# Fp32 decoder on one core: earlier expert weights, a swapped copy and exponential, and filler matmuls

## The edit

A bf16 tile of ones is kept in SBUF, and matmuls of it, whose result nothing reads, are put ahead of TensorE's waits: 16 at the start of each norm that turns its output, one before each pair of tiles there, 8 before the weights of each linear projection, and 6 before those of an output projection. In the two cross attentions ScalarE now issues the copy of an earlier unit before the exponential of this one instead of after it. In the last sublayer the weights get three slots that live through all its stages; the first shared half and the first routed expert are loaded during the two norms, the second shared half during the routed stage. There the gate and up weights and the down weights have semaphores of their own and are each loaded when the product that last read their slot is done, TensorE computes an expert's down product before the next expert's up product, and the down product waits for the hidden rows piece by piece. The tile that holds the gathered rows doubles as the turned rows of the router.

```diff
+                pool.memset(c.idle[:], 1.0)
...
+def keep_going(c, pe, bank, n):
+        pe.matmul(bank, c.idle[:, 0:P], c.idle[:], start=True, stop=True)
 
...
                 def _(pe):
+                    keep_going(c, pe, unread[:], 16)
                     for pr in range(PAIRS):
                         pe.wait_ge(s["ready"], pr + 1)
                         if pr >= 4:
                             pe.wait_ge(s["copied"], pr - 3)
+                        keep_going(c, pe, unread[:], 1)
...
                     if pr == 0:
+                        keep_going(c, pe, out[:, 3, :], 6)
                         pe.wait_ge(s["w_in"], 16 * len(loads))
                         continue
...
             def _(pe):
+                keep_going(c, pe, ps[:, 7, :], 8)
                 pe.wait_ge(w_in, total)
...
             def _(pe):
+                keep_going(c, pe, ps[:, 3, :], 8)
                 pe.wait_ge(w_in, total)
...
+                        if n == 0 and held is None:
                             pe.wait_ge(s[f"w_in{j}"], (i + 1) * (16 * loads))
                         for m in range(MI):
                             q = u * MI + m
...
-                for e in range(E + 1):
-                    j = e % 2
-                    if e < E:
-                        if e >= 2:
-                            sp.wait_ge(s["xg"], e - 1)
-                        load_weights(sp, pieces(rows_in, xr, e, j), s[f"x_in{j}"])
-                        if e >= 2:
-                            sp.wait_ge(s["down"], e - 1)
-                        load_weights(sp, [(w1[:, j, 0], w_gate[e].rearrange("(k p) m -> p k m", p=P)),
-                                          (w1[:, j, 1], w_up[e].rearrange("(k p) m -> p k m", p=P)),
-                                          (w2[:, j], w_down[e].rearrange("(k p) m -> p k m", p=P))], s[f"w_in{j}"])
-                    if e >= 1:
-                        sp.wait_ge(s["er"], e)
-                        for sb, row in pieces(rows_out, er, e - 1, 1 - j):
-                            sp.dma_start(row, sb).then_inc(s[f"stored{1 - j}"], 16)
+                def bring_rows(e):
+                    load_weights(sp, pieces(rows_in, xr, e, e % 2), s[f"x_in{e % 2}"])
+
+                def bring_up(e):
+                    load_weights(sp, [(w1[e % 2][:, 0, 0], w_gate[e].rearrange("(k p) m -> p k m", p=P)),
+                                      (w1[e % 2][:, 0, 1], w_up[e].rearrange("(k p) m -> p k m", p=P))], s[f"up_in{e % 2}"])
+
+                def bring_down(e):
+                    load_weights(sp, [(w2[e % 2][:, 0], w_down[e].rearrange("(k p) m -> p k m", p=P))], s[f"down_in{e % 2}"])
+
+                bring_rows(0)
+                bring_rows(1)
+                bring_up(1)
+                bring_down(1)
+                load_weights(sp, later, s["later_in"])
+                for e in range(E):
+                    if e + 2 < E:
+                        sp.wait_ge(s["xg"], e + 1)
+                        bring_rows(e + 2)
+                        sp.wait_ge(s["up"], (e + 1) * MI)
+                        bring_up(e + 2)
+                        sp.wait_ge(s["down"], e + 1)
+                        bring_down(e + 2)
+                    sp.wait_ge(s["er"], e + 1)
+                    for sb, row in pieces(rows_out, er, e, e % 2):
+                        sp.dma_start(row, sb).then_inc(s[f"stored{e % 2}"], 16)
+                sp.wait_ge(s["later_in"], 16 * len(later))
                 for j in range(2):
                     sp.wait_ge(s[f"stored{j}"], E // 2 * 16 * PIECES)
...
                     j = e % 2
-                    pe.wait_ge(s[f"w_in{j}"], (e // 2 + 1) * 48)
+                    if e >= 1:
+                        pe.wait_ge(s[f"up_in{j}"], (e + 1) // 2 * 32)
                     pe.wait_ge(s["xg"], e + 1)
                     for m in range(MI):
                         if e * MI + m >= 2:
                             pe.wait_ge(s["h"], e * MI + m - 1)
                         for g in range(2):
...
                         pe.wait_ge(s["er"], e)
-                    pe.wait_ge(s["h"], (e + 1) * MI)
+                        pe.wait_ge(s[f"down_in{j}"], (e + 1) // 2 * 16)
                     for q in range(SC):
                         for m in range(MI):
-                            last = pe.matmul(ps[0:CW[q], 6 + q // 2, (q % 2) * D:(q % 2 + 1) * D], hT[:, j, m, q * P:q * P + CW[q]],
-                                             w2[:, j, m, :], start=(m == 0), stop=(m == MI - 1))
+                            if q == 0:
+                                pe.wait_ge(s["h"], e * MI + m + 1)
+                            last = pe.matmul(ps[0:CW[q], 6 + q // 2, (q % 2) * D:(q % 2 + 1) * D], hT[:, m, q * P:q * P + CW[q]],
+                                             w2[j][:, 0, m, :], start=(m == 0), stop=(m == MI - 1))
                     last.then_inc(s["down"], 1)
 
 
                 turn(0)
-                up(0)
-                for e in range(1, E + 1):
-                    if e < E:
-                        turn(e)
-                        up(e)
-                    down(e - 1)
+                for e in range(E):
+                    up(e)
+                    if e + 1 < E:
+                        turn(e + 1)
+                    down(e)
 
             @block.scalar
...
-                            dve.wait_ge(s["sil"], e * MI + m + 1)
-                            if e >= 2 and m == 0:
-                                dve.wait_ge(s["down"], e - 1)
-                            dve.tensor_tensor(hT[:, e % 2, m, :], gated[:, m % 2, :], ps[:, 3 + 2 * (m % 2), 0:C], ALU.mult).then_inc(s["h"], 1)
-                    if e >= 1:
-                        store(e - 1)
+                for e in range(E):
+                    for m in range(MI):
+                        dve.wait_ge(s["sil"], e * MI + m + 1)
+                        if e >= 1 and m == 0:
+                            dve.wait_ge(s["down"], e)
+                        dve.tensor_tensor(hT[:, m, :], gated[:, m % 2, :], ps[:, 3 + 2 * (m % 2), 0:C], ALU.mult).then_inc(s["h"], 1)
+                    store(e)
 
...
                 for u in range(U + 2 * QT + 2):
+                    if LAG <= u < U + LAG:
+                        copy(u - LAG)
                     if u < U:
                         act.wait_ge(s["shift"], u + 1)
                         if u >= EB:
                             act.wait_ge(s["turned"], u - EB + 1)
                         act.activation(ex[:, u % EB, 0:W], sc[:, u % 3].rearrange("p h n -> p (h n)"), ACT.Exp,
                                        scale=DH ** -0.5).then_inc(s["exp"], 1)
-                    if LAG <= u < U + LAG:
-                        copy(u - LAG)
                     if u >= 3 * QT + 1 and u % QT == 1:
...
-    ctx, (wgt, wsel, idx, one, feat, got) = tile_ctx(c, [("l3f_wgt", [P, NT, E], F32), ("l3f_wsel", [P, NT, 2], F32), ("l3f_idx", [P, NT, 2], I32),
-                                                         ("l3f_one", [P, NT, 2], F32), ("l3f_feat", [P, NT, D], F32),
-                                                         ("l3f_got", [P, 2, NT, D], F32)])
+    half = d["l3f_sg"].shape[2]
+    W1, W2 = [P, 1, 2, KC, half], [P, 1, half // P, D]
+    assert d["l3f_g"].shape[2] == half
+    ctx, tiles = tile_ctx(c, [("l3f_wgt", [P, NT, E], F32), ("l3f_wsel", [P, NT, 2], F32), ("l3f_idx", [P, NT, 2], I32),
+                              ("l3f_one", [P, NT, 2], F32), ("l3f_got", [P, 2, NT, D], F32)]
+                          + [(f"l3f_w{g}_{j}", (W1, W2)[g - 1], F32) for j in range(3) for g in (1, 2)])
+    wgt, wsel, idx, one, got = tiles[0:5]
+    w1, w2 = tiles[5::2], tiles[6::2]
     rows_in, rows_out = c.rows_in, c.rows_out
...
+
+    def weights(slot, gate, up, down):
+        return [(w1[slot][:, 0, 0], gate.rearrange("(k p) m -> p k m", p=P)), (w1[slot][:, 0, 1], up.rearrange("(k p) m -> p k m", p=P)),
+                (w2[slot][:, 0], down.rearrange("(k p) m -> p k m", p=P))]
+
+    def shared(j):
+        return d["l3f_sg"][j], d["l3f_su"][j], d["l3f_sd"][j]
+
     with ctx:
-        fill(c, "l3f_ones", one[:], 1.0)
-        norm_transpose(c, "l3f_ln", c.x, dst_tok=feat, dst_T=c.xT)
-        with nc.sbuf_tensor("l3f_rT", [P, KC, N], F32) as rT:
-            norm_transpose(c, "l3f_rms", feat, dst_T=rT, eps=float(np.finfo(np.float32).eps), rms=True)
+        with nc.sbuf_tensor("l3f_feat", [P, NT, D], F32) as feat:
+            fill(c, "l3f_ones", one[:], 1.0)
+            norm_transpose(c, "l3f_ln", c.x, dst_tok=feat, dst_T=c.xT, ahead=weights(1, *shared(0)))
+            rT = got[:, 0].rearrange("p t d -> p (t d)").rearrange("p (k n) -> p k n", k=KC)
+            norm_transpose(c, "l3f_rms", feat, dst_T=rT, eps=float(np.finfo(np.float32).eps), rms=True,
+                           ahead=weights(0, d["l3f_g"][0], d["l3f_u"][0], d["l3f_d"][0]))
             route(c, "l3f_route", rT, d["l3f_r"], wgt, top=2, idx=idx, wsel=wsel, empty=rows_in)
 
```

(76 more changed lines are left out.)

## What the kernel has to compute

```python
x = x + _L2_xattn_ref(_layernorm(x), ctx_1024, ctx_1024, ...)   # 16 heads, scores clipped
x = x + _L3_xattn_ref(_layernorm(x), ctx_1024, ...)             # self and cross attention, gated
...
def _L3_ffn_ref(x, router_w, rg, ru, rd, sg, su, sd):           # 8 experts, top 2, capacity 320
    xg = xf[dispatch]
    gate = jax.nn.silu(jnp.einsum('ech,ehi->eci', xg, rg))
    up = jnp.einsum('ech,ehi->eci', xg, ru)
    eout = jnp.einsum('eci,eih->ech', gate * up, rd)
    ...
    shared = jax.nn.silu(x @ sg) * (x @ su) @ sd
    return shared + SCALE * routed.reshape(b, s, h)
```

## Where the time went without the edit

| | before |
|---|---|
| median of 3 runs, us | 7237.83 (7233.55 to 7242.99) |
| profiled execution, us | 7241.67 |
| its span, us | 7239.9 |
| TensorE busy | 5510.7 us, 76% |
| VectorE busy | 3642.3 us, 50% |
| ScalarE busy | 2190.5 us, 30% |
| GpSimd busy | 981.7 us, 14% |
| DMA | 104.17 MB, mean 14 GB/s |
| mean granted TensorE clock | 0.896 of full speed |

### Profiler output for the unedited kernel

One profiled execution on the slowest core, in us unless ns is written; L12 is line 12 of the kernel. 1 busy time (PEld: TensorE's weight loads), 2 busy tenths in 40 slices (PEclk: granted clock), 3 DMA queues, 4 the chain that ended last, 5 costly groups with the idle time before them and its releaser, 6 DMA issues. The chain is left out here.

```text
span 7239.9 us, 73744 instructions
## 1 busy us (share of the span) xinstructions
PE 5510.7 (76%) x25118; PEld 3301.1 (46%) x25118; DVE 3642.3 (50%) x5886; ACT 2190.5 (30%) x3174; POOL 981.7 (14%) x736
## 2 busy tenths in 40 slices
PE   6777777699877257746968778877787787769769
PEld 3333332266545133333646666666653233335545
DVE  5665568611334767954545565555545555551112
ACT  3544468522162121012222222222213544331101
POOL 2011000000100123423211111111101100121001
PEclk8999989899898589968979999999998999889889
DMA  0000000000000000000000000000000000000220
GB/s 33 7 7 3 5 5 0 12 18 17 20 5 8 21 15 13 0 11 31 0 6 5 5 5 4 5 5 5 5 12 12 4 4 4 7 21 26 102 90 18
DMA packets 72572, 104.17 MB, mean 14 GB/s; under 512 B 13542, under 2 KB 56122, under 8 KB 71544
## 3 DMA queue, kind: packets, MB, share of 16 engines
q1 hardware_dynamic: 69240, 96.68, 4.1%
q0 software_dynamic: 3072, 4.25, 0.2%
HBM read 93.51 MB, written 11.53 MB: 15 GB/s over the span
## 5 line engine op out<-in xcount | busy, mean ns | idle before, releaser
L658 DVE TENSOR_REDUCE l3x_s_negmax<-l3x_s_ps 128x1 f32<-128x1024 f32 x256 | 304.3, 1219 | 130.5 <-PE l3x_s_ps L463 130.4
L1064 PE MATMUL l0x_rho<-l0x_z,l0x_sel 128*77 128x512 f32 x616 | 303.5, 617 | 75.6 <-DVE l0x_z L1028 70.6
L658 DVE TENSOR_REDUCE l0a_negmax<-l0a_ps 128x1 f32<-128x1024 f32 x256 | 304.1, 1218 | 88.9 <-PE l0a_ps L463 87.5
L999 ACT ACTIVATE l0x_h<-l0x_feT,l0x_txb 128x1024 f32 x308 | 331.3, 1139 | 20.8 <-DVE l0x_z L1028 18.8
L628 ACT ACTIVATE l3x_s_pt<-l3x_s_ps 128x1024 f32<-128x1024 f32 x256 | 247.2, 1023 | 130.6 <-PE l3x_s_ps L523 130.1
L2677 PE MATMUL l3a_p_ps<-l3a_wsb,xT 128*128 128x512 f32 x512 | 243.7, 640 | 49.2 <-issue 41.2
L463 PE MATMUL l0a_ps<-l0a_part,l0a_qm 128*128 128x512 bf16 x512 | 169.9, 416 | 130.4 <-DVE l0a_negmax L658 77.4
L1382 DVE SCALAR_TENSOR_TENSOR x_res<-l0f_e_ps,l0f_wgt,x_res 128x256 f32<-128x256 f32 x128 | 61.9, 483 | 389.1 <-PE l0f_e_ps L1342 389.1
L463 PE MATMUL l3x_s_ps<-l3x_s_part,l3x_s_qm 128*128 128x512 bf16 x512 | 168.0, 412 | 114.2 <-DVE l3x_s_negmax L658 62.5
L1330 PE MATMUL l0f_e_ps<-xT,l0f_e_w 128*128 128x512 f32 x512 | 226.9, 598 | 10.5 <-DMA l0f_e_b<-in_l0f_b 10.5
L1342 PE MATMUL l0f_e_ps<-l0f_e_w,l0f_e_hT 128*128 128x256 f32 x1024 | 225.6, 379 | 0.0
(11 more groups left out here) (800 smaller groups left out, 12096.3 us busy)
## 6 DMA issues: line engine op xcount, KB each, us to landing
l0f_e_w<-in_l0f_W SPq DMA_DIRECT2D x16, 512.0 KB, 4.4
l3f_e_w<-in_l3f_g SPq DMA_DIRECT2D x8, 1024.0 KB, 6.1
l3f_e_w<-in_l3f_u SPq DMA_DIRECT2D x8, 1024.0 KB, 8.1
l3f_e_w<-in_l3f_d SPq DMA_DIRECT2D x8, 1024.0 KB, 11.1
l3a_wsb<-in_l3a_w SPq DMA_DIRECT2D x9, 512.0 KB, 3.4
l0a_w<-in_l0a_wqk SPq DMA_DIRECT2D x8, 512.0 KB, 3.3
x_res<-in_x SPq DMA_DIRECT2D x1, 2048.0 KB, 8.4
l1a_qkw_cs<-in_l1a_cs SPq DMA_DIRECT2D x2, 1024.0 KB, 8.1
```

The source lines that it names most:

```text
L658: dve.tensor_reduce(negmax[:, m // HC, m % HC, :], ps[:, bank:bank + 2, :], AX.XY, ALU.max, negate=True).then_inc(s["mx_done"], 1)
L999: last = act.activation(h[:, t % 2, k, :], feT[:, k, bass.ds(bi * S, S)], ACT.Tanh, bias=txb[:, k, bass.ds(bi * S2 + t, 1)])
L1064: last = pe.matmul(rho[0:S2, hf, :], sel[:, S2 - 1 - t:2 * S2 - 1 - t], z[:, t % 2, hf * 512:(hf + 1) * 512], start=(t == 0), stop=(t == S ...
```

## A guess before measuring

It took TensorE, starved by DMA, as the last sublayer's limit and a ring as the clipped cross attention's. 7238 - 112 - 25 - 53 - 5 - 15 = 7028 us; 6970 to 7085 for 8 in 10.

## Timing with the edit

Faster: a run takes 3.2% less time than it did.

The changed kernel takes 7007.29 us (median of 4 runs, 6999.82 to 7013.19) against 7236.1 us beside it: a ratio of 0.9682, 95% interval 0.9665 to 0.9699, so 229 us less. The profiled execution took 6999.82 us with a span of 6998.1.

The account below looks back on a forecast made before the run.

Parts of the forecast that it names:

- -112: Routed experts, last sublayer: loading each piece as its slot frees removes nearly all 97.6 us of DMA waits; net -112 us.
- The clock term: Routed experts: clock granted at 0.81, so 463 ns records should approach 379 ns; 43 us at best, say 27.
- allowance of 12 us for first rows and hand-overs: Routed experts: 12 us subtracted from the expected saving for first rows and hand-overs.
- The shared weights: Last sublayer's two shared halves, waiting 22.9 and 17.7 us: loading weights stages earlier saves 25 us, part being stage start.
- The ring in the clipped cross attention: Clipped cross attention: copy first makes the ring span three units, not two; 5.2 to 3.5 us per unit, -53 us.
- The unclipped cross attention: Unclipped cross attention: shares the edit of copy and exponential order, -5 us.
- The fillers: All stages: filler matmuls raise the clock from 0.50, one filler per pair costs some back; -15 us.
- a later start loses a microsecond or two: Stages with fillers: estimated that a later start of the clock loses only a microsecond or two.

## Afterwards

### Why the prediction was right

It forecast 7028 us, in a range of 6970 to 7085, and 7007 was measured.

**The main cause: the loads of the routed experts no longer end just when TensorE wants them.** The stage of eight routed experts went from 342.2 to 234.7 us, 107.5 of the 229. In it TensorE's idle time before the gate and up matmuls fell from 59.2 to 0.8 us and that before the row transposes from 38.4 to 5.0; before, all but 0.8 us of it was ended by DMA. That is 91.8 us of the 107.5. The prediction had -112, and put it down to loading each piece as its slot comes free. That reason was too narrow, for the 91.8 us have three parts.

The weights of the third to the eighth expert made up 49.9 us, 7.6 to 9.1 each. Before, an expert's three loads were issued only after the down product that freed their slot, and directly behind that product TensorE wanted them. With an expert's three loads again issued together behind the down product, but the new order of the products (down product before the next up product), the stage took 234.6 us; with the old order of the products, but the loads in pieces, it took 241.8; and in neither did a matmul wait for weights. What counts is the distance between the product that frees a slot and the one that reads it again: old order and whole loads left none, and either part restores about one expert's work (234.7/8 = 29 us), against 4.9 to 7.0 us in which 1 MB landed after the change.

The rows of these six experts made up 32.9 us, 5.3 to 5.8 each. Before, the one DMA queue issued them behind the store of an earlier expert's result, just before TensorE needed them. One expert of the kernel before (start, length, instruction, and in brackets the idle time before it):

```profile
6758.61 0.89 SPq L1452 DMA_DIRECT2D rows_out<-l3f_e_er  x2
6759.55 1.14 SPq L734 DMA_DIRECT2D l3f_e_xr<-rows_in  x2
...
6762.96 1.52 PE L1469 MATMUL l3f_e_ps<-ident,l3f_e_xr 128*128 128x128 f32 x6 [5.46 <-DMA l3f_e_xr<-rows_in]
...
6772.33 0.90 PE L1481 MATMUL l3f_e_ps<-l3f_e_xg,l3f_e_w 128*128 128x320 f32 x1 [7.84 <-DMA l3f_e_w<-in_l3f_d]
```

The change brings them two experts ahead. The first expert's weights made up 8.5 us, and now land during a norm. Both runs named above keep these two parts of the change: that they are worth 32.9 and 8.5 us is read from the waits in the trace, and was not shown by putting them back.

Two slots were there before as well: the Trainium skill (Trainium Kernel Development and Optimization, Best Practices) asks for double buffering to overlap DMA with compute, and by this case's trace that is not enough where the slot is freed too late, with some 83 of the 97.6 us waited from the third expert on, the first that needed a slot to be freed.

**The clock term was oversized.** The prediction expected that TensorE, no longer waiting, would also be granted a higher clock, worth 27 us. The granted clock was 0.81 in a stretch of the stage before and 1.00 after. The prediction took 463 ns, the mean of the 320-column records, and scaled a 512-column record to 379 ns for them. But their median was 432 ns before already:

```profile
L1481 PE MATMUL l3f_e_ps<-l3f_e_xg,l3f_e_w x512: 432/432/903, 6709.0 to 7017.6; 128*128 128x320 f32 x171
```

It is 433 after, so most of these matmuls had run at the full clock, and the mean fell only to 439. The records also overlap (512 of 463 ns would be 237 us, and lie in 152.7 us of busy time), so a difference of means times their number is no time. Busy time fell by 10.8 us there and by 3.8 in the transposes. The allowance of 12 us for first rows and hand-overs was too large as well (5.8 us of idle time are left), which made up for half of that, so the sum was only 4.5 us off. That closeness is in part luck.

**The shared weights: -25 forecast, 25 measured.** Without fillers the first shared half began 12.6 us sooner after the norm ahead of the router, and in every kernel the second began some 12 us sooner after the routed stage. Their 3 MB each land during the norms and the routed stage.

**The ring in the clipped cross attention: -53 forecast, 61 measured.** A unit went from 5.19 to 3.32 us where 3.5 was forecast. The copy of an older unit stood behind this unit's exponential on ScalarE; the next transposes wait for that copy, and the next scores stand behind the transposes on TensorE. So two units shared one pass of the whole chain. Putting the copy first lets three share it. With the old order and the transposes two units further behind, a unit still took 5.06 us: distance in units doesn't open a ring that closes through the order of one engine's program.

**The unclipped cross attention: -5 forecast, about -12 measured.** Its unit went from 3.17 to 2.85 us, and with the copy put back behind the exponential the stage took 121.0 us against 120.9 before. The prediction gave it no sum. This and the 8 us more from the ring are part of why the measured time is lower than forecast; some 10 us more lie in no term of its sum.

**The fillers: -15 forecast, -14.5 measured, but by luck: not a small gain everywhere, but the balance of a gain and a loss.** Four kernels differ in fillers alone (medians of 4 runs each):

| | norms without | norms with |
|---|---|---|
| projections without | 7021.8 us | 7044.7 us |
| projections with | 6984.9 us | 7007.3 us |

By these medians the fillers ahead of the projections' weights give 37 us and those in the norms cost 22 to 23. Taken against the old kernel's executions beside each (7236.1 to 7240.3 us) it is 33 to 37 and 20 to 24, and by the one profiled execution of each kernel 34 to 45 and 12 to 23, where that of the changed kernel is the fastest of its four. So both signs are sure and the sizes are good to some 10 us.

Part of the norms' cost shows in the runs of transposes. The 15 of them took 107.9 us in all with the norms' fillers and 101.9 without any, and 109.4 against 101.0 where the projections have theirs. In the norm of the gated cross attention's sublayer the transposes started over 5.7 us without fillers and 6.7 with them, though their median fell from 421 to 273 ns. The 16 matmuls at that norm's start ran at the full clock; then TensorE idled, and when the transposes began the clock was at 0.50 again (changed kernel, first the 16, then the first transposes):

```profile
5361.00:5365.00 4.00, 2.83 (x14) 1.43 (x16) 3.04 (x10) 0.00 (x0) 0.00 (x0) 1.00 0.00 0
...
5370.00:5372.00 2.00, 1.55 (x6) 1.23 (x7) 2.00 (x8) 0.05 (x1) 0.00 (x0) 0.50 0.00 0
```

There the one matmul before each pair took back more than the clock gave. Another part lies behind a norm: the product of the last sublayer's router took 8.7 us with the norms' fillers and 7.0 without, with the clock falling within it. The stretch 2 to 4 us after its start, with and without:

```profile
6376.00:6378.00 2.00, 2.00 (x4) 0.41 (x3) 0.00 (x0) 0.00 (x0) 0.00 (x0) 0.50 0.95 393
...
6366.50:6368.50 2.00, 2.00 (x6) 0.42 (x5) 0.00 (x0) 0.00 (x0) 0.00 (x0) 1.00 1.02 422
```

The rest of the norms' cost was not traced to single instructions. The gain of the projections' fillers is largest where the stage behind them would hold the low clock over its whole length. The cross softmax of layer 1 ran at 0.50 of full clock (1.2 GHz) without fillers, and in a profiled execution of the changed kernel at 1.00 (2.4 GHz) in 19.2 us instead of 28.2. The prediction's estimate that a later start loses a microsecond or two left such stages out; the cost of the norms' fillers, which it only mentioned, hid that in the total.

Summed without fillers: routed stage 107.7, cross attentions 61.3 and 12.8, shared halves 12.6 and 12.2 make 206.6 of the 219.8 us between the spans of the two profiled executions, 7239.9 and 7020.1. Of the other 13 us, 6.7 lie in the delta attention of layer 3, which the change doesn't touch and whose projections were 2.0 us longer to 9.8 us shorter than before from execution to execution; the rest was not traced.

### What to carry to other kernels

For a slot of weights, count the work between the instruction that frees it and the one that reads it again, and compare it with the landing time; two slots with none between them wait as if there were one. Look too at what stands ahead of a load in its queue: here a store held back the rows of every expert from the third on. Where a loop is slower per unit than any of its engines, follow the program order of each engine around the ring and move the step that belongs to an older unit ahead of the one that waits for the newest. Put filler matmuls only where TensorE waits anyway for a load and real work follows at once, and measure each place by itself: here one place paid some 37 us and another, where TensorE idled again between the fillers and the work, cost some 23.

### What the runs showed of the hardware that was not expected

A busy TensorE can stay at its low clock. In the cross softmax of layer 1 without fillers it was counted busy in 5.00 of 5.00 us, window after window, at a granted clock of 0.50. It can also fall there from the full clock: with the fillers in place and whole loads of weights in the routed stage, the clock was 1.00 when this stage began and fell within its first few microseconds, and the exponentials started over 2345.2 - 2319.1 = 26.1 us (26.3 without fillers), against 17.7 in the changed kernel:

```profile
2316.00:2319.00 3.00, 1.70 (x11) 1.12 (x9) 1.04 (x5) 1.21 (x1) 0.50 (x2) 1.00 0.00 0
2319.00:2321.00 2.00, 1.44 (x7) 1.45 (x8) 0.59 (x4) 1.14 (x6) 0.00 (x0) 0.67 0.01 4
2321.00:2323.00 2.00, 2.00 (x8) 1.73 (x8) 1.03 (x6) 0.57 (x3) 0.00 (x0) 0.50 0.03 8
...
2326.00:2331.00 5.00, 5.00 (x21) 4.47 (x20) 2.35 (x11) 1.69 (x9) 0.00 (x0) 0.50 0.00 0
```

With the old order of the products and loads in pieces it fell in the same way. So the gain of 9 us in this stage came in three of the five profiled executions that had the projections' fillers, and which it was is not explained by the change. The Trainium skill (TensorE: Matmul & The Clock Gate, Part 1) says that the default state is throttled and that activity releases it. The two levels, 0.50 and 1.00, agree with this trace. That activity releases it can't be read off the profile's busy time: a stage counted busy in 5.00 of 5.00 us stayed at 0.50, and here the measurement decides.
